# A graph kernel with two layer norms on one core: stages in a written-out order, other loads first, the last group's bias through TensorE

## The chip, the cores and the metric

One core of a Trainium2 chip runs the kernel. The metric is the device time of one execution in microseconds, lower is better; the program has one launch.

## The reference, cut to what matters

```python
def reference(x, adj, alpha_train, w, d, fc_in_w, fc_in_b, node_vec1, node_vec2, W, b):
    # x (16, 512, 128), adj (512, 512)
    def L0(x, adj_mx, alpha_train, w, d, fc_in_w, fc_in_b):
        h = einsum('bnd,ed->bne', x, fc_in_w) + fc_in_b
        alph = sigmoid(alpha_train)[:, None]
        w_eff = w * clip(d, 0, 1) @ w.T
        for _ in range(8):
            ax = einsum('nm,bmd->bnd', adj_mx, h)
            h = h + (alph * 0.5 * (ax - h) + h @ w_eff - h + x) / 8
        return h
    def L1(x, adj, node_vec1, node_vec2, W, b):
        adaptive = softmax(relu(node_vec1 @ node_vec2), axis=1)
        outputs = [x]
        for a in (adj, adj, adaptive):
            s = sum(a, axis=1)[None, :, None]
            outputs += [x * s, x * s * s]
        return concatenate(outputs, axis=2) @ W + b
    x = layernorm(x + L0(x, adj, ...))
    return layernorm(x + L1(x, adj, ...))
```

## The kernel before, in words

The eight steps of the first layer are one polynomial in a node matrix A (512 x 512, from adj and alpha) and a feature matrix C (128 x 128, from w and d). The kernel forms A2 = A A and A3 = A A2 once, and from the powers of C nine coefficient blocks R (3 x 3 blocks of 128 columns). For each of the 16 images it then takes y1 = x A^T and y2 = x A2^T ("y1", "y2", 12 products each, into the banks `left`), and multiplies y0, y1, y2 with R ("R", n, t: four row tiles of nine products, into `right_pair`). The images stand in five groups of 4, 4, 4, 2 and 2. For a group, Horner's last two steps with A3 are "O1" and "O2" (four tiles of twelve products). Then for each of the four row tiles u of the group: squares and their sum ("sq1", "ss1"), deviation ("sd1"), transposition on PE ("T"), the product with the centred W ("W", in halves of two images), and on it the second layer norm ("sq2", "ss2", "nr2") and the store.

Every float32 product that needs precision is taken in parts: an operand is split into a high part (ACT copies it to fp32r) and a low part (DVE or POOL subtracts), and `three` (lines 289 to 294) does high x high, high x low and low x high. So behind each result in PSUM stand an ACT copy and a DVE or POOL subtraction before PE can use it again. "AT" splits the transposed adjacency into A1T_hi and A1T_lo (line 401 on ACT, 654 on DVE, 570 on POOL for block 1), after "ATd" has put the diagonal in (648). "splitx" makes x_hi and x_lo (459, 589), "splitxT" y0T_hi and y0T_lo (466, 600), "As" and "Ah" the scaled adjacency U_hi and U_lo (415, 688, 420, 575). "C1", "C2", "C34", "C58" are powers of C on PE, "Rsum" their sums on DVE (708), `fc` (972, in the A2 stage) three products of fc_in_w with them, "RC" and "RClo" the finished R. "vec", "vback", "vecT", "gbias" carry the bias vector through the node powers, "soft", "softe", "softn" make the adaptive row sums, "wp" centres W. The DVE part of "W" (`mix`, 896 to 918) adds bias times deviation (line 910, once per image) and the two scaled column blocks (915); ACT scales the adaptive parts (519) and POOL adds them (621, 625).

Each engine runs its own program. Which stages an engine runs is a table at the end of its block, and the order is one list, ORDER, that all engines walk:

```python
def run(stages):
    for stage in ORDER:
        if stage[0] in stages:
            stages[stage[0]](*stage[1:])
```

So ORDER sets where a stage stands in each queue, and semaphores set when it may start. Before, ORDER is made of a written list FIRST, a function `second(g)` that gives every group the same pattern, a list LAST, and a few insertions (`spill`). SP issues the loads: alpha, x of image 0, the four blocks of adjT, x of image 1, the four blocks of adj, fc_in_w, its bias, xT and the rest. ACT's queue issues wT, d and alphaB (into gi_row) first.

Of the kernel before, what the change touches and what calls it, by code (L numbers as in the profile page):

```python
# [6 lines left out]
def graph_resnorm_kernel(nc, x, xT, adjP, adjT, alpha, alphaB, wT, dvec, fcw, bin_, nv1T, nv2, W, bout, out):  # L7
# [34 lines left out]
    with ctx:  # L42
# [100 lines left out]
        tail = pb("tail", [P, 512])  # L143
        A2_BANKS = [right[0][:, :], right[1][:, :], wide[:, 0, :], wide[:, 1, :]]
# [40 lines left out]
            sem, ("sq2_done", "ss2_step", "rt2_done", "nr2_step", "out_ready"))  # L185
        stored = [sem(f"stored{i}") for i in range(NT)]

        FIRST = [("ATd", 0), ("splitx", 0), ("ATd", 1), ("AT", 0), ("ATd", 2), ("AT", 1), ("ATd", 3), ("AT", 2),
                 ("AT", 3), ("gate",), ("wT",), ("splitx", 1), ("As", 0), ("As", 1), ("Ah", 0), ("y1", 0), ("C1",),
                 ("Ah", 1), ("As", 2), ("C2",), ("Ah", 2), ("As", 3), ("row",), ("y1", 1), ("C34",), ("Ah", 3),  # L190
                 ("Rsum", 1), ("Rsum", 2), ("C58",), ("Rsum", 3), ("Rsum", 4), ("Rsum", 5), ("Rsum", 6), ("Rsum", 7),
# [5 lines left out]
                 ("vec", 0), ("y2", 3), ("splitx", 5), ("vback", 0), ("R", 2, 0), ("vec", 1),  # L197
                 ("R", 2, 1), ("vback", 1), ("R", 2, 2), ("soft", 1), ("R", 2, 3), ("vec", 2), ("splitxT", 4),
                 ("R", 3, 0), ("softe", 1), ("vecT",), ("R", 3, 1), ("softn", 1), ("R", 3, 2), ("gbias",), ("y1", 4),
                 ("base", 0), ("base", 1), ("R", 3, 3), ("base", 2), ("base", 3)]  # L200
# [987 lines left out]
```

## Time and profile before

| what | value |
|---|---|
| median of 3 runs | 422.86 us (422.84 to 423.21) |
| the profiled execution | 423.32 us |
| its span on the core | 421.7 us |
| PE busy | 387.3 us (92%) |
| DVE, ACT, POOL busy | 239.3, 176.0, 147.0 us |
| DMA | 16.10 MB, mean 38 GB/s |
| chain that ended last | PE 74%, DVE 15%, ACT 5% |

The span is the time between the first and the last recorded event of one profiled execution; the device time has some 1.6 us around it. Busy time of PE is modelled and counts a product until its result is out, so products overlap in it; the distance between the starts of two products says more. Idle time of an engine counts only where another waits for it. In lists of waits, a wait is put down to the event that came last.

### The profile page before, as it was taken

What the parts mean: (1) busy time and instruction counts of PE and PEld (TensorE: products, weight loads), DVE (VectorE), ACT (ScalarE), POOL (GpSimd) and SP (SyncE); (2) the same over time, 40 slices, a digit from 0 to 9 for tenths busy, and PEclk for the clock granted to TensorE, in tenths of its full rate; (3) what the DMA queues carried; (4) which work ended last, traced back from release to release, by engine and by line L of the source; (5) the groups of instructions that cost most, each with busy time, mean ns of one, the idle gap of its engine ahead of it and who ended that gap; (6) DMA issues with size and microseconds to landing.
All of it is one profiled execution on the core that took longest, in us unless ns stands there. A gap on an engine that the chain in (4) does not pass through costs nothing.

```text
span 421.7 us, 6000 instructions
## 1 busy us (share of the span) xinstructions
PE 387.3 (92%) x2077; PEld 341.2 (81%) x2077; DVE 239.3 (57%) x692; ACT 176.0 (42%) x493; POOL 147.0 (35%) x163
## 2 busy tenths in 40 slices
PE   0999999899989999999999999999998999999940
PEld 0777988679768999998888999988888888999940
DVE  4696262444457566464265765552657565766785
ACT  3714433213155354553233554632424545345444
POOL 4523330313461253452511625525115443213331
PEclk9999999999999999999999999999999999999995
DMA  7901210101000001302000013010000001000001
GB/s 225 272 2 50 78 49 0 50 2 50 2 1 26 0 7 46 99 27 85 16 25 0 2 51 99 7 45 0 2 0 1 26 26 51 2 0 27 14 12 50
DMA packets 16373, 16.10 MB, mean 38 GB/s; under 512 B 1564, under 2 KB 11036, under 8 KB 16344
## 3 DMA queue, kind: packets, MB, share of 16 engines
q1 hardware_dynamic: 15912, 15.40, 11.9%
q8 instruction: 16, 0.26, 0.2%
q10 hardware_dynamic: 432, 0.33, 0.2%
q14 instruction: 13, 0.11, 0.1%
HBM read 11.53 MB, written 4.19 MB: 37 GB/s over the span
## 4 chain that ended last, share of the span: by engine, by line
PE 74%; DVE 15%; ACT 5%; issue 3%; DMA 2%; POOL 1%; SPq 0%; ACTq 0%; DVEq 0%; POOLq 0%
PE left L292 13%; PE left L294 13%; PE left L293 13%; PE right_pair L292 7%; PE right_pair L294 7%; PE right_pair L293 7%; PE wide L292 3%; PE wide L294 3%; PE wide L293 3%; DVE late L915 2%; DVE RF L708 2%; DMA Z<-in_adjT 2%; DVE late L910 1%; PE turn L1123 1%; PE tail L294 1%
## 5 line engine op out<-in xcount | busy, mean ns | idle before, releaser
L621 POOL TENSOR_TENSOR adapt<-adapt 128x256 f32<-128x256 f32 x32 | 23.6, 737 | 97.4 <-ACT adapt L519 97.4
L600 POOL TENSOR_TENSOR y0T_lo<-xt_in,y0T_hi 128x512 fp32r<-128x512 f32 x16 | 20.7, 1292 | 69.2 <-ACT y0T_hi L466 69.2
L292 PE MATMUL left<-A1T_hi,x_hi 128*128 128x512 f32 x64 | 26.6, 416 | 10.0 <-DVE A1T_lo L654 10.0
L519 ACT ACTIVATE adapt<-tail,a 128x256 f32<-128x256 f32 x60 | 25.0, 470 | 24.5 <-PE tail L294 24.5
L589 POOL TENSOR_TENSOR x_lo<-x_in,x_hi 128x512 fp32r<-128x512 f32 x16 | 21.0, 1315 | 38.6 <-ACT x_hi L459 38.5
L606 POOL TENSOR_TENSOR U_lo<-Z,U_hi 128x512 fp32r<-128x512 f32 (+1 forms) x20 | 21.4, 1070 | 34.1 <-ACT U_hi L489 34.1
L915 DVE SCALAR_TENSOR_TENSOR late<-wide,s,late 128x256 f32<-128x256 f32 x60 | 29.0, 484 | 2.1
L292 PE MATMUL left<-Z_hi,A3T_hi 128*128 128x512 f32 (+1 forms) x80 | 28.1, 352 | 1.6 <-DVE Z_lo L848 1.6
L292 PE MATMUL left<-U_hi,A3T_hi 128*128 128x512 f32 (+1 forms) x80 | 28.2, 353 | 0.0
L481 ACT ACTIVATE Z_hi<-right_pair 128x128 fp32r<-128x128 f32 x64 | 17.2, 269 | 26.2 <-PE right_pair L294 26.0
L294 PE MATMUL left<-Z_hi,A3T_lo 128*128 128x512 f32 (+1 forms) x80 | 28.0, 350 | 0.0
L293 PE MATMUL left<-Z_lo,A3T_hi 128*128 128x512 f32 (+1 forms) x80 | 28.0, 350 | 0.0
L293 PE MATMUL left<-U_lo,A3T_hi 128*128 128x512 f32 (+1 forms) x80 | 28.0, 349 | 0.0
L294 PE MATMUL left<-U_hi,A3T_lo 128*128 128x512 f32 (+1 forms) x80 | 28.0, 349 | 0.0
L543 ACT ACTIVATE late<-late,r 128x128 f32<-128x128 f32 x64 | 20.9, 392 | 16.5 <-DVE r L937 16.5
L845 DVE TENSOR_TENSOR Z<-right_pair,g_bias 128x128 f32<-128x128 f32 x48 | 13.9, 289 | 24.3 <-ACT Z L482 24.1
L292 PE MATMUL left<-A2T_hi,x_hi 128*128 128x512 f32 x64 | 25.4, 397 | 2.3 <-DVE Z L856 1.4
L625 POOL TENSOR_TENSOR late<-late,adapt 128x256 f32<-128x256 f32 x32 | 23.5, 735 | 9.8 <-DVE late L915 8.5
L835 DVE TENSOR_TENSOR y2T_lo<-left,y2T_hi 128x512 fp32r<-128x512 f32 x16 | 11.1, 692 | 27.8 <-ACT y2T_hi L471 27.8
L293 PE MATMUL left<-A1T_lo,x_hi 128*128 128x512 f32 x64 | 25.8, 403 | 0.0
L294 PE MATMUL left<-A1T_hi,x_lo 128*128 128x512 f32 x64 | 25.8, 402 | 0.0
L294 PE MATMUL left<-A2T_hi,x_lo 128*128 128x512 f32 x64 | 25.3, 395 | 0.0
(243 smaller groups left out, 1171.8 us busy)
## 6 DMA issues: line engine op xcount, KB each, us to landing
x_in<-in_x SPq DMA_DIRECT2D x16, 256.0 KB, 3.0
xt_in<-in_xT SPq DMA_DIRECT2D x16, 256.0 KB, 2.8
out<-late SPq DMA_DIRECT2D x12, 256.0 KB, 2.4
Z<-in_adjT SPq DMA_DIRECT2D x4, 256.0 KB, 6.8
late<-in_adjP SPq DMA_DIRECT2D x4, 256.0 KB, 6.9
out<-late SPq DMA_DIRECT2D x8, 128.0 KB, 1.8
gi_row<-in_alphaB ACTq DMA_DIRECT2D x1, 256.0 KB, 6.5
wp<-in_W SPq DMA_DIRECT2D x1, 192.0 KB, 5.7
```

Source lines behind the costliest of these rows:

```text
L292: pe.matmul(bank, weights[0], moving[0], start=first, stop=False)
L293: pe.matmul(bank, weights[0], moving[1], start=False, stop=False)
L294: return pe.matmul(bank, weights[1], moving[0], start=False, stop=last)
L481: nc.scalar.activation(Z2[0][:, t, b * D:(b + 1) * D], bank[:, 2 * D:3 * D], ACT.Copy)
L519: last = nc.scalar.activation(parts[:, m, :, :], tail_v[:, :, m * D:(m + 1) * D], ACT.Copy, scale=factor[:, u:u + 1])
L543: last = nc.scalar.activation(unit(outb, g, u)[:, b, :], unit(res, g, u)[:, b, :], ACT.Copy, scale=r2[:, u, b:b + 1])
L589: nc.gpsimd.tensor_tensor(xs[1][:, n % 2, :, :].rearrange("p t d -> p (t d)"), x_in[:, n % GB, :], f32(xs[0][:, n % 2, :, :].rearrange("p ...
L600: nc.gpsimd.tensor_tensor(yT[0][1][:, n % 2, :], xt_in[:, n % GB, :], f32(yT[0][0][:, n % 2, :]), ALU.subtract).then_inc(xts_low, 1)
L606: nc.gpsimd.tensor_tensor(U[1][:, t, 0:nb * D], flat(Z1[:, t, 0:nb, :]), f32(U[0][:, t, 0:nb * D]), ALU.subtract).then_inc(u_low, 1)
L621: nc.gpsimd.tensor_tensor(parts[:, 0, :, :], parts[:, 0, :, :], parts[:, 1, :, :], ALU.add).then_inc(adapt_sum, 1)
L625: nc.gpsimd.tensor_tensor(r, r, parts[:, 0, :, :], ALU.add).then_inc(res_full, 1)
L915: v.scalar_tensor_tensor(r, pair[:, :, n * D:(n + 1) * D], factor[:, u:u + 1], r, ALU.mult, ALU.add).then_inc(mixed, 1)
```

## The change

- ORDER is one written-out list of all stages, without `second`, FIRST, LAST and `spill`. The stages are the same, with one more, ("wpa",): POOL's additions to W, which were in "wp".
- Loads: ACT's queue issues x of image 0 and block 1 of adjT. SP issues alpha, blocks 0, 2 and 3 of adjT, wT, d, then x of image 1 and adj as before; alphaB (gi_row) comes behind fc_in_w's bias.
- x_lo of image 0 and the low half of block 1 of adjT are made by DVE; POOL made them before.
- PE starts with three products of zeros (128 x 512, float32) into `wide`; DVE clears their operand first.
- y1 of image 0 takes each block's high x high product as soon as the high half is there, one block ahead of the products with low halves.
- In the last group (L) the bias enters through PE: POOL writes two diagonal matrices of the deviations (`sd_diag`), and PE adds their product with bias_c to the W bank. ACT copies the plain column block out of PSUM (`plain`), and DVE adds the first scaled block to it; DVE's two bias additions for each unit are gone.
- A3(0) waits block by block, and the first R of a group waits until the O2 of the group before has read Z0.

```diff
-        FIRST = [("ATd", 0), ("splitx", 0), ("ATd", 1), ("AT", 0), ("ATd", 2), ("AT", 1), ("ATd", 3), ("AT", 2),
-                 ("AT", 3), ("gate",), ("wT",), ("splitx", 1), ("As", 0), ("As", 1), ("Ah", 0), ("y1", 0), ("C1",),
...
+        ORDER = [("splitx", 0), ("gate",), ("ATd", 0), ("ATd", 1), ("AT", 0), ("ATd", 2), ("AT", 1), ("ATd", 3),
+                 ("wT",), ("AT", 2), ("AT", 3), ("splitx", 1), ("As", 0), ("y1", 0), ("C1",), ("Ah", 0), ("Rsum", 1),
...
@@ SP
-            load_x(0)
-            for t in range(NT):
+            for t in (0, 2, 3):
                 load(t)
+            sp.dma_start(wT_in[:, 0, :], wT).then_inc(w_loaded, 16)
+            sp.dma_start(dcol[:, 0:1], dvec.rearrange("(p a) -> p a", a=1)).then_inc(d_loaded, 16)
             load_x(1)
...
+            sp.dma_start(gi_row[:, :], alphaB).then_inc(row_loaded, 16)
@@ ACT
-            for dst, src, loaded in (
-                    (wT_in[:, 0, :], wT, w_loaded),
-                    (dcol[:, 0:1], dvec.rearrange("(p a) -> p a", a=1), d_loaded),
-                    (gi_row[:, :], alphaB, row_loaded)):
-                act.dma_start(dst, src).then_inc(loaded, 16)
+            act.dma_start(x_in[:, 0, :], x_v[:, 0:1, :].squeeze(1)).then_inc(x_loaded[0], 16)
+            act.dma_start(AT[:, 1, :], adjT[:, 1, :]).then_inc(adjT_loaded[1], 16)
...
+                if g == L:
+                    nc.scalar.activation(plain[:, u % 2, :, :], MIX_BANKS[mix_set(g, u)][0][:, :, 0:D],
+                                         ACT.Copy).then_inc(plain_taken, 1)
@@ POOL
+            def deviation1(g, u):
+                if g == L:
+                    pool.wait_ge(sd1_step, NORM1 * (NT * g + u + 1))
+                    if u >= 2:
+                        pool.wait_ge(wide_made, w_at[("W", g, u - 2, 0)] + 1)
+                    for b in range(SIZES[g]):
+                        last = nc.gpsimd.tensor_scalar(sd_diag[:, u % 2, b, :], ident[:, :], sd[0][:, u, b:b + 1], None,
+                                                       ALU.mult)
+                    last.then_inc(diag_made, 1)
@@ DVE, mix
+                if g < L:
+                    for t in range(2):
+                        b = 2 * half + t
+                        last = v.scalar_tensor_tensor(unit(res, g, u)[:, b, :], bias_c[:, :], sd[0][:, u, b:b + 1],
+                                                      pair[:, t, 0:D], ALU.mult, ALU.add)
+                    last.then_inc(mixed, 1)
+                    dve.wait_ge(mixed, MIX * at + 1)
+                else:
+                    dve.wait_ge(plain_taken, u + 1)
+                v.scalar_tensor_tensor(r, pair[:, :, D:2 * D], s1[:, u:u + 1], r if g < L else plain[:, u % 2, :, :],
+                                       ALU.mult, ALU.add).then_inc(mixed, 1 if g < L else 2)
@@ PE
+            pe.wait_ge(idle_set, 1)
+            for _ in range(3):
+                pe.matmul(wide[:, 0, :], idle[:, 0:P], idle, start=True, stop=True)
...
+            def y_first():
+                bank = left[left_at[("y1", 0)] % 2][:, :]
+                pe.wait_ge(xs_high, 1)
+                for step in range(NT + 1):
+                    if step < NT:
+                        pe.wait_ge(at_high, step + 1)
+                        pe.matmul(bank, xs[0][:, 0, step, :], TA[0][0][:, step, :], start=step == 0, stop=False)
+                    if step == 0:
+                        continue
+                    kt = step - 1
+                    if kt == 0:
+                        pe.wait_ge(x0_low, 1)
+                    pe.matmul(bank, xs[1][:, 0, kt, :], TA[0][0][:, kt, :], start=False, stop=False)
+                    pe.wait_ge(at_low, kt + 1)
+                    last = pe.matmul(bank, xs[0][:, 0, kt, :], TA[0][1][:, kt, :], start=False, stop=kt == NT - 1)
+                last.then_inc(left_made, 1)
+                c1()
@@ PE, mix
-                    three(pe, pair[:, t, 0:PW], weights, [a[:, 0:PW] for a in WC], True, True)
+                    three(pe, pair[:, t, 0:PW], weights, [a[:, 0:PW] for a in WC], True, g < L)
...
+                if g == L:
+                    pe.wait_ge(diag_made, u + 1)
+                    for t in range(2):
+                        last = pe.matmul(pair[:, t, 0:D], sd_diag[:, u % 2, t, :], bias_c[:, :], start=False, stop=True)
```

The order on DVE at the start, where adjT (`Z` is its tile here) is split; before:

```order
L648 SCALAR_TENSOR_TENSOR Z<-ident,cog,Z 128x128 [waits gate_step,adjT_loaded0]
L648 SCALAR_TENSOR_TENSOR Z<-ident,cog,Z 128x128 [waits adjT_loaded1]
L654 TENSOR_TENSOR A1T_lo<-Z,A1T_hi 128x512 [waits at_high]
L648 SCALAR_TENSOR_TENSOR Z<-ident,cog,Z 128x128 [waits adjT_loaded2]
L648 SCALAR_TENSOR_TENSOR Z<-ident,cog,Z 128x128 [waits adjT_loaded3]
L654 TENSOR_TENSOR A1T_lo<-Z,A1T_hi 128x512 [waits at_high] x2
L658 RECIPROCAL gcol<-gi 128x4
L659 TENSOR_TENSOR gi<-gi 128x4
```

and of the change:

```order
L659 SCALAR_TENSOR_TENSOR Z<-ident,cog,Z 128x128 [waits gate_step,adjT_loaded0]
L659 SCALAR_TENSOR_TENSOR Z<-ident,cog,Z 128x128 [waits adjT_loaded1]
L664 TENSOR_TENSOR A1T_lo<-Z,A1T_hi 128x512 [waits at_high]
L659 SCALAR_TENSOR_TENSOR Z<-ident,cog,Z 128x128 [waits adjT_loaded2]
L664 TENSOR_TENSOR A1T_lo<-Z,A1T_hi 128x512 [waits at_high]
L659 SCALAR_TENSOR_TENSOR Z<-ident,cog,Z 128x128 [waits adjT_loaded3]
L683 TENSOR_REDUCE wTmean<-wp_more 128x1 [waits w_loaded]
L685 TENSOR_SCALAR dcol<-dcol 128x1 [waits d_loaded]
L687 TENSOR_SCALAR wTmean<-wTmean 128x1 [waits d_step]
L689 TENSOR_SCALAR wp_more<-wp_more,wTmean 128x128 [waits d_step]
L690 TENSOR_SCALAR wTs<-wp_more,dcol 128x128
L664 TENSOR_TENSOR A1T_lo<-Z,A1T_hi 128x512 [waits at_high] x2
```

Block 1's low half has come to DVE (x_lo of image 0 too, five rows ahead of the first shown), and the wT stage (wTmean to wTs) stands ahead of the last two low halves instead of behind them.

The order on PE from vback(0), the products with `fold`, to vec(1), the products with `Vs`; of each R stage its first and last product stand here. Before:

```order
L1025 MATMUL turn<-fold,hs 128x4 [waits v_rows]
L1025 MATMUL turn<-fold,hs 128x4 x3
L292 MATMUL right_pair<-R_hi,y0T_hi 128x384 [waits right_drained,left_drained,xts_low]
L294 MATMUL right_pair<-R_hi,y2T_lo 128x384
L1013 MATMUL wide<-A3T_hi,Vs 8x512 [waits p_low,v_step]
```

and of the change:

```order
L1055 MATMUL turn<-fold,hs 128x4 [waits v_rows]
L1055 MATMUL turn<-fold,hs 128x4 x3
L288 MATMUL right_pair<-R_hi,y0T_hi 128x384 [waits right_drained]
L290 MATMUL right_pair<-R_hi,y2T_lo 128x384
L1084 MATMUL tail<-hT_hi 128x512 [waits relu_done]
L288 MATMUL right_pair<-R_hi,y0T_hi 128x384 [waits right_drained]
L290 MATMUL right_pair<-R_hi,y2T_lo 128x384
L1043 MATMUL wide<-A3T_hi,Vs 8x512 [waits p_low,v_step]
```

A second R stage and a soft product now stand between the two.

The order on DVE near the end, from the mixing of unit 2 of the last group (`wide`) over that of unit 3 (`right_pair`); `ss` and `var` are ss2, `inv` to `r` are nr2. Before:

```order
L910 SCALAR_TENSOR_TENSOR late<-bias_c,sd,wide 128x128 [waits wide_made,sd1_step,out_ready]
L910 SCALAR_TENSOR_TENSOR late<-bias_c,sd,wide 128x128
L915 SCALAR_TENSOR_TENSOR late<-wide,s,late 128x256 [waits mixed] x2
L921 TENSOR_REDUCE ss<-hs 128x2 [waits sq2_done]
L923 SCALAR_TENSOR_TENSOR var<-var,ss 128x2 [waits ss2_step]
L930 RECIPROCAL inv<-root 128x2 [waits rt2_done]
L932 SCALAR_TENSOR_TENSOR quo<-var,inv 128x2 [waits nr2_step]
L935 TENSOR_TENSOR sd<-quo,root 128x2 [waits nr2_step]
L937 RECIPROCAL r<-sd 128x2 [waits nr2_step]
L910 SCALAR_TENSOR_TENSOR late<-bias_c,sd,right_pair 128x128 [waits wide_made,sd1_step,out_ready]
L910 SCALAR_TENSOR_TENSOR late<-bias_c,sd,right_pair 128x128
```

and of the change:

```order
L936 SCALAR_TENSOR_TENSOR late<-wide,s,RF 128x256 [waits wide_made,plain_taken,out_ready]
L939 SCALAR_TENSOR_TENSOR late<-wide,s,late 128x256 [waits mixed]
L945 TENSOR_REDUCE ss<-hs 128x2 [waits sq2_done]
L947 SCALAR_TENSOR_TENSOR var<-var,ss 128x2 [waits ss2_step]
L936 SCALAR_TENSOR_TENSOR late<-right_pair,s,RF 128x256 [waits wide_made,plain_taken,out_ready]
L939 SCALAR_TENSOR_TENSOR late<-right_pair,s,late 128x256 [waits mixed]
L945 TENSOR_REDUCE ss<-hs 128x2 [waits sq2_done]
L947 SCALAR_TENSOR_TENSOR var<-var,ss 128x2 [waits ss2_step]
L954 RECIPROCAL inv<-root 128x2 [waits rt2_done]
L956 SCALAR_TENSOR_TENSOR quo<-var,inv 128x2 [waits nr2_step]
L959 TENSOR_TENSOR sd<-quo,root 128x2 [waits nr2_step]
```

The bias additions are gone, and nr2 of unit 0 has moved from between the two mixings to behind them.

## Rows read from the trace of the kernel before

**Rows 1.** Timeline of the first 20 us: start, duration (us), engine, line, operation, xcount
```profile
7.89 0.35 DVE L648 SCALAR_TENSOR_TENSOR Z<-ident,cog,Z 128x128 f32<-128x128 f32 x1 [3.83 <-DMA Z<-in_adjT]
8.28 0.63 ACT L401 ACTIVATE A1T_hi<-Z 128x512 fp32r<-128x512 f32 x1 [2.69 <-DVE Z L648]
...
9.15 0.69 DVE L654 TENSOR_TENSOR A1T_lo<-Z,A1T_hi 128x512 fp32r<-128x512 f32 x1
...
9.97 1.28 POOL L570 TENSOR_TENSOR A1T_lo<-Z,A1T_hi 128x512 fp32r<-128x512 f32 x1 [3.05 <-ACT A1T_hi L401]
9.98 0.77 PE L292 MATMUL left<-A1T_hi,x_hi 128*128 128x512 f32 x1 [9.98 <-DVE A1T_lo L654]
...
13.18 0.45 PE L293 MATMUL left<-A1T_lo,x_hi 128*128 128x512 f32 x1
...
14.14 0.28 DVE L666 TENSOR_REDUCE wTmean<-wp_more 128x1 f32<-128x128 f32 x1
14.16 0.40 PE L294 MATMUL left<-A1T_hi,x_lo 128*128 128x512 f32 x1
...
15.53 0.58 PE L292 MATMUL left<-A1T_hi,x_hi 128*128 128x512 f32 x1
...
19.50 0.59 PE L292 MATMUL right_pair<-A1T_hi,U_hi 128*128 128x512 f32 x1
```

**Rows 2.** Waits of PE: whom it waited for, us in total, times, longest
```profile
PE right_pair L292 <- DVE hT_lo L893: 1.8, 1, 1.8
PE left L292 <- DVE Z_lo L848: 1.6, 2, 1.0
PE left L292 <- DVE Z L856: 1.4, 1, 1.4
PE turn L1123 <- DVE hT_lo L893: 1.3, 1, 1.3
PE wide L1013 <- DVE Vs L746: 1.1, 1, 1.1
PE wide L292 <- issue: 1.1, 1, 1.1
PE turn L1123 <- DVE hs L869: 1.0, 2, 0.5
PE left L292 <- DVE A2T_lo L698: 0.9, 1, 0.9
PE wide L292 <- ACT adapt L519: 0.8, 1, 0.8
```

**Rows 3.** Busy time of each engine from 400 to 410 us
```profile
core 0: us, PE busy (x) PEld busy (x) DVE busy (x) ACT busy (x) POOL busy (x), PEclk, DMA share, GB/s
400.00:410.00 10.00, 5.83 (x38) 5.24 (x36) 8.63 (x32) 3.91 (x13) 3.22 (x5) 1.00 0.04 13
```

**Rows 4.** Chain that ended last, up to 38 us: start, us, what
```profile
3.08 7.11 DMA Z<-in_adjT
...
10.22 1.19 DVE Z L648
...
36.77 0.47 PE left L292
```

**Rows 5.** Line 972, fc's first product: ns min/median/max, first and last start
```profile
L972 PE MATMUL turn<-Z,fcw_in x2: 590/592/594, 26.1 to 26.6; 128*128 128x512 f32 x2
```

**Rows 6.** Timeline of the last two mixings, 408 to 412 us
```profile
408.24 0.61 DVE L910 SCALAR_TENSOR_TENSOR late<-bias_c,sd,wide 128x128 f32<-128x128 f32 x2
...
408.81 0.72 POOL L621 TENSOR_TENSOR adapt<-adapt 128x256 f32<-128x256 f32 x1 [1.68 <-ACT adapt L519]
408.88 1.00 DVE L915 SCALAR_TENSOR_TENSOR late<-wide,s,late 128x256 f32<-128x256 f32 x2
...
411.75 0.61 DVE L910 SCALAR_TENSOR_TENSOR late<-bias_c,sd,right_pair 128x128 f32<-128x128 f32 x2
```

**Rows 7.** Line 708, first C power: ns min/median/max
```profile
L708 DVE SCALAR_TENSOR_TENSOR RF<-Z,identdt x7: 276/279/1384, 22.1 to 25.5; 128x128 f32<-128x128 f32 x7
```

**Rows 8.** Timeline of POOL at 22 us
```profile
22.50 1.45 POOL L575 TENSOR_TENSOR U_lo<-late,U_hi 128x512 fp32r<-128x512 f32 x1 [1.37 <-ACT U_hi L420]
```

More of the change, by code:

```diff
@@ L185, in graph_resnorm_kernel @@
             sem, ("sq2_done", "ss2_step", "rt2_done", "nr2_step", "out_ready"))
+        diag_made, plain_taken = map(sem, ("diag_made", "plain_taken"))
         stored = [sem(f"stored{i}") for i in range(NT)]
-        FIRST = [("ATd", 0), ("splitx", 0), ("ATd", 1), ("AT", 0), ("ATd", 2), ("AT", 1), ("ATd", 3), ("AT", 2),
-                 ("AT", 3), ("gate",), ("wT",), ("splitx", 1), ("As", 0), ("As", 1), ("Ah", 0), ("y1", 0), ("C1",),
-                 ("Ah", 1), ("As", 2), ("C2",), ("Ah", 2), ("As", 3), ("row",), ("y1", 1), ("C34",), ("Ah", 3),
-                 ("Rsum", 1), ("Rsum", 2), ("C58",), ("Rsum", 3), ("Rsum", 4), ("Rsum", 5), ("Rsum", 6), ("Rsum", 7),
[5 rows of a table removed]
[L197 to L200, printed above, removed]
@@ L252, in graph_resnorm_kernel @@
-        ORDER = FIRST + [stage for g in range(1, G) for stage in second(g)] + LAST
-        spill = [("W", 2, 3, 0), ("ss2", 2, 2), ("nr2", 2, 2), ("W", 2, 3, 1), ("sq2", 2, 3), ("ss2", 2, 3), ("nr2", 2, 3)]
-        ORDER[ORDER.index(("O1", 3, 1)):ORDER.index(("O1", 3, 1))] = spill[0:1]
-        ORDER[ORDER.index(("O1", 3, 2)):ORDER.index(("O1", 3, 2))] = spill[1:3]
-        ORDER[ORDER.index(("O1", 3, 3)):ORDER.index(("O1", 3, 3))] = spill[3:4]
-        ORDER[ORDER.index(("O2", 3, 0)):ORDER.index(("O2", 3, 0))] = spill[4:]
+        L = G - 1
@@ new lines, in graph_resnorm_kernel @@
+        ORDER = [("splitx", 0), ("gate",), ("ATd", 0), ("ATd", 1), ("AT", 0), ("ATd", 2), ("AT", 1), ("ATd", 3),
[6 rows of a table added]
+                 ("A3", 3), ("vec", 0), ("splitx", 3), ("R", 1, 1), ("vback", 0), ("R", 1, 2), ("soft", 1),
+                 ("R", 1, 3), ("vec", 1), ("y1", 2), ("y2", 2), ("vback", 1), ("softn", 0), ("splitx", 4), ("y1", 3),
+                 ("splitxT", 2), ("vec", 2), ("y2", 3), ("R", 2, 0), ("splitxT", 3), ("R", 2, 1), ("softe", 1),
+                 ("R", 2, 2), ("vecT",), ("R", 2, 3), ("y1", 4), ("R", 3, 0), ("soft", 2), ("softn", 1),
+                 ("splitxT", 4), ("gbias",), ("base", 0), ("R", 3, 1), ("R", 3, 2), ("base", 1), ("R", 3, 3),
[47 rows of a table added]
@@ L625, in mix @@
                 nc.gpsimd.tensor_tensor(r, r, parts[:, 0, :, :], ALU.add).then_inc(res_full, 1)
-            run({"AT": at_split, "Ah": a_split, "W": mix, "wp": wp_low, "splitx": split_x, "splitxT": split_xT,
-                 "O1": outer1, "base": base})
+            run({"Ah": a_split, "W": mix, "wpa": wp_add, "wp": wp_low, "splitx": split_x,
+                 "splitxT": split_xT, "O1": outer1, "base": base, "sd1": deviation1})
         @block.vector
@@ L632, in _ @@
             v = nc.vector
+            v.memset(idle, 0.0).then_inc(idle_set, 1)
             dve.wait_ge(ident_step, 2)
@@ L843, in inner @@
                 dve.wait_ge(right_copied, at + 1)
+                if g and b == 0:
+                    dve.wait_ge(left_drained, left_at[("O2", g - 1, t)] + 1)
                 if g:
@@ L1078, in stage @@
                     last.then_inc(left_made, 1)
[L1079 to L1080 removed]
+                    if n == 1 and i == 1:
+                        c34()
                 return stage
```

109 lines of the change are left out of this document (33 added, 76 removed), and 57 rows, old and new, of tables (FIRST, ORDER).

## The prediction

> **What bounds the kernel now.** I read the timeline of the first 20 us first, then PE's waits, then the last stretch engine by engine. The 16 images are fixed TensorE work, and PE works nearly all the time, so the span is PE's work, plus PE's idle time, plus what comes behind its last product. The reader is to see three things. Ahead of its first product PE stands still for 9.98 us [rows 1]. In the middle it waits little: 1.4 and 1.1 us (late set-up), 1.6, 1.1, 1.0 and 0.8 us (the passage to the two small groups), 0.9 us (ahead of y2 of image 0), and 1.8 and 1.3 us in the last group [rows 2]. At the end DVE is busy 8.63 of the 10 us from 400 to 410, PE only 5.83 [rows 3]: there DVE sets the end. So the start, some 9 us of waits and DVE's tail can be won, and the change of order has to be costed wait by wait.
>
> **1. The start.** The last block of adjT lands at 10.19 us (3.08 + 7.11), and its update on DVE then takes 1.19 us [rows 4], where the first took 0.35 [rows 1]. The difference stands beside POOL's low half of block 1 (9.97 to 11.25), which the change gives to DVE. Then come ACT's high half (0.63) and DVE's low half (0.69), and the last product of y1(0) begins at 14.16 [rows 1]. In the changed kernel gi_row (256 KB) and wT (64 KB) no longer stand ahead of adjT, and block 3 is the fourth issue on SP instead of the sixth. Between the update of block 0 at 7.89 and the landing of block 3 three blocks of 256 KB came in 2.3 us [rows 1, 4], 0.77 each, so 320 KB are 1.0 us; I take 0.9, with 0 and 1.2 as bounds. Block 3 then lands at 9.3. DVE has its update, 0.35; wT, which runs from 14.14 to about 15.1 [rows 1] and now stands ahead of the last two low halves, 1.0; and two low halves, 1.4. That is 12.05, and two products behind it make 12.5, where y1(0) ended at 14.4 (14.16 and one product of 0.245). C1 no longer waits for wT, so y1(1), begun at 15.53, begins at 12.5 + 0.4 = 12.9. Its x needs ACT behind the four high halves (9.3 + 0.35 + 2 x 0.63 = 10.9) and POOL (1.28): 12.2, just in time. A2 began 3.97 us behind y1(1) (19.50 - 15.53) [rows 1], so now at 16.9; to its end it took 16.4 us (36.77 less the wait of 0.9, less 19.50) [rows 1, 2, 4]: 33.3. y2(0), begun at 36.77, can follow at once if DVE is through with the C powers: **-3.5 us**. Bounds: -2.4 if a wait as now remains, -4.2 if the loads gain all they can. PE takes high halves alone while it waits; I count nothing for it, as DVE's low halves end last.
>
> The zero products: three of 512 columns with f32 operands, as fc's first, which is two records begun at 26.1 and 26.6 [rows 5], so 0.9 each and 1.8 at half the pace: some 5.4 us from about 1.1 us on. They are over at 6.5, before block 0 is split (8.9 now, 7.89 + 0.35 + 0.63; about 7.7 with the loads earlier). The clock: from 9.98 to 13.18 seven products took 3.20 us, 0.46 each, from 13.18 to 14.16 four took 0.98, 0.245 each [rows 1]. PE had done nothing before the slow ones; 512 columns are 0.43 at 1.2 GHz and 0.21 at 2.4, so these are the two levels. The zero products can thus save up to 7 x 0.21 = 1.5 us of PE's time. I count 0: even at the slow pace twelve products from 7.7 on end 0.7 us behind DVE at most. The cover is DVE's low halves; if they were gone it would be worth up to 1.5. The Trainium skill, "TensorE: Matmul & The Clock Gate", Part 1, has an idle array start at half clock until it has been kept busy; by that rule alone one would book the whole 1.5 us.
>
> **2. Late set-up.** vback(0) and vec(1) have one R stage between them on PE (nine products of 384 columns, at 0.245 for 512 some 1.6 us), and DVE's copies between them left a wait of 1.1 us [rows 2]. Now two R stages and a soft product stand there, which covers the chain of 2.7. The wait of 1.4 us for Z L856 [rows 2] came from DVE centring W behind POOL's additions to it, with the drain of O1(0,3) queued behind; in the new order "wpa" and "wp" stand ahead of O1(0,0), where two left banks give PE two stages of twelve products, 5.9 us. Both go: **-2.5 us**; bounds 0 and -2.5. Next late there is POOL's low half of W, needed only at the first W.
>
> **3. Passage to the small groups.** The waits of 1.6, 1.1, 1.0 and 0.8, 4.5 together [rows 2], come from DVE and ACT, which mix W between drains that PE needs. The new order spreads the R stages of images 14 and 15 between W and O2 of group 3, so that 3.2 us of R stand between W(3,0), W(3,1) and W(3,2), where a mixing takes 1.6 on DVE (0.61 + 1.00) [rows 6]. I take two thirds: **-3.0 us**; bounds 0 and -4.5.
>
> **4. Last group.** DVE loses two bias additions for each of four units, 0.61 us a pair [rows 6]: -2.5. Between the mixing of unit 2 (408.24) and of unit 3 (411.75) stand 3.5 us, of which 1.6 are mixing [rows 6]; the other 1.9 are ss2 and nr2 of unit 0. They move, ss2 of unit 1 (0.5) comes in: -1.4. T(4,2) moves ahead of O2(4,3), so that hT has 1.4 us more, where PE waited 1.3 [rows 2]: -1.2. Added, on the path once each: ACT's copy of 128x256 (0.63 for 128x512 is its upper bound, half of that its lower), +0.4; two f32 products of 128 columns on PE, a quarter of 0.9 each, +0.4; POOL's two diagonals, which no row shows, each between 0.35 (DVE's update, same shape [rows 1]) and 0.72 (POOL's addition of twice the width [rows 6]), 0.8 together and half hidden, +0.4. Together **-3.9 us**; bounds -1.5 and -5.5. The other units' additions lie beside DVE's queue.
>
> **5. New waits.** An order this long will open waits that the old profile can't show. I put in two of the smallest listed size, 0.8 [rows 2]: **+1.6 us**, bounds 0 and +5.4 (three of the largest, 1.8). The added wait of the first R of a group is for an O2 drain ahead of it in DVE's own queue, so nothing.
>
> **Sum.** -3.5 - 2.5 - 3.0 - 3.9 + 1.6 = -11.3. The profiled execution took 423.32 us (span 421.7), so 412.0; the median of the runs is 0.46 below it, so 411.6. Terms 1 and 4 look rather short than long to me (the wait of 0.9 and the stall of the update go for certain), so I say **411.0 us**.
>
> **The rivals.**
> *DVE locked out by POOL.* L708 is one operation seven times: median 279 ns, one took 1384 [rows 7], beside POOL's subtraction of 1.45 us [rows 8]. The new order puts this chain beside four subtractions instead of one and a multiplication, so two more stalls of 1.1, and it ends with fc with hardly 0.5 us to spare: +1.9 at the start. In the last group POOL gets eight more operations; if two of them stall DVE for 1.1, +2.2. Together 415.1. For it: the row. Against: DVE's mixing reads PSUM for one operand. The Trainium skill, "SBUF — State Buffer", section "SBUF: two separate sides", has the ports that the two share as an exclusive lock, where "the other fully blocks"; L708 agrees (1384 ns, about one subtraction in all).
> *All comes, no new wait.* -3.5 - 2.5 - 4.5 - 5.5 = -16.0, 406.9. Against: every wait has to go.
> *Slower: y0T_lo late.* POOL's split of xT no longer stands right behind the first R of the image before, but behind W's additions. POOL needs twice some 1.3 us for it [rows 1], with ACT's half between. If R(n,0) waited for it in 12 images, it decides from 11.3 / 12 = 0.95 us each; at 1.6 us each, 19 us, it gives 430. Against: in the written order 5 us of PE work and more stand between splitxT and its R.
> *The order does nothing:* waits only move, and the start is given back at fc: 422.9.
>
> **How the numbers follow.** Forecast case (408 to 414) 0.63; DVE locked out 0.18; all comes 0.11; slower 0.05; nothing 0.03. A measurement of this kernel tells 0.2% from no change. So faster 0.92, same 0.03, slower 0.05. The range leaves out these last two and the outer parts of the second and third: 405.5 to 417.5.
>
> **What would show it.** y2(0) starts between 32.5 and 35 (before 36.77); the first products are some 0.24 us apart from the start; no wait at vec(1) or at y2 of image 4; PE's waits between 320 and 395 are under 2 us together; no 3.5 us between the last two mixings. I am wrong if y2(0) still starts after 36, if waits appear in groups 1 and 2, where PE has none now, or if DVE's stalls beside POOL grow in the last 15 us.

## The result and the profile after

The changed kernel takes 408.67 us (median of 4 runs, 408.5 to 409.31) against 422.98 us: ratio 0.966, 95% interval 0.965 to 0.968. The profiled execution took 408.72 us with a span of 406.8 us, 14.9 us less than before. The forecast was 411.0.

First the page's line of PE: busy time, share of the span, instructions.

```profile
PE 391.2 (96%) x2099; PEld 344.1 (85%) x2099; DVE 236.9 (58%) x687; ACT 178.1 (44%) x497; POOL 150.2 (37%) x169
```

Its share is 96% instead of 92%. Its busy time is 3.9 us longer than before (387.3), while the zero products, from 1.44 to 5.74 us, take 4.3. PE's waits after, in the columns of [rows 2]:

```profile
PE wide L972 <- DVE hs L643: 1.4, 1, 1.4
PE left L1097 <- ACT A1T_hi L400: 1.3, 2, 1.1
PE right_pair L1192 <- POOL RF L622: 1.2, 1, 1.2
PE left L1105 <- DVE A1T_lo L664: 0.9, 1, 0.9
PE wide L288 <- issue: 0.8, 2, 0.5
PE right_pair L288 <- DVE Z_lo L867: 0.3, 1, 0.3
PE turn L1169 <- DVE hT_lo L912: 0.2, 1, 0.2
```

Between y2 of image 0 and the last group the waits of 1.4, 1.1 (Vs), 1.6, 1.0 (half of which lay in the last group) and 0.8 us [rows 2] are gone; the 0.8 us of "issue" and 0.3 us for Z_lo are what this view still lists outside the start and the end. The 1.4, 1.3 and 0.9 us stand ahead of or within y1 of image 0. At the end the waits of 1.8 and 1.3 us for hT_lo [rows 2] are gone but for 0.2; the only long one there is new, 1.2 us for POOL's diagonals.

The timeline of the start answers [rows 1] (start, duration, engine, line, operation):

```profile
5.71 0.61 DVE L659 SCALAR_TENSOR_TENSOR Z<-ident,cog,Z 128x128 f32<-128x128 f32 x2 [0.34 <-DMA Z<-in_adjT]
...
6.87 0.93 PE L1097 MATMUL left<-A1T_hi,x_hi 128*128 128x512 f32 x2 [1.13 <-ACT A1T_hi L400]
...
8.23 0.35 DVE L659 SCALAR_TENSOR_TENSOR Z<-ident,cog,Z 128x128 f32<-128x128 f32 x1
...
9.40 2.37 DVE L664 TENSOR_TENSOR A1T_lo<-Z,A1T_hi 128x512 fp32r<-128x512 f32 x2
...
9.85 1.37 POOL L589 TENSOR_TENSOR x_lo<-x_in,x_hi 128x512 fp32r<-128x512 f32 x1 [6.56 <-ACT x_hi L458]
...
11.82 0.50 PE L1105 MATMUL left<-A1T_lo,x_hi 128*128 128x512 f32 x1 [0.94 <-DVE A1T_lo L664]
...
16.27 0.59 PE L288 MATMUL right_pair<-A1T_hi,U_hi 128*128 128x512 f32 x1
```

The reader is to see five things. Block 0 of adjT is updated at 5.71, 2.2 us earlier than before (7.89 [rows 1]), and this is the last time that DVE waits for a load of adjT (0.34 us): the later blocks are there before DVE gets to them. Block 3 is updated at 8.23, 2.0 us earlier than before (10.22 [rows 4]), and in 0.35 us. PE's first real product comes at 6.87 instead of 9.98. DVE's last two low halves take 2.37 us together, though one alone is 0.69: POOL's x_lo of image 1 runs from 9.85 to 11.22 beside them. So y1 of image 0 ends with the product at 11.82, and A2 begins at 16.27 (19.50 before). y2 of image 0 then begins here:

```profile
32.45 0.39 PE L288 MATMUL left<-A2T_hi,x_hi 128*128 128x512 f32 x1
```

It was 36.77 [rows 4]. To see where the rest went, a second point helps, the first product of O2 of the last group, after and before:

```profile
379.86 0.28 PE L288 MATMUL left<-U_hi,A3T_hi 128*128 128x256 f32 x1
```

```profile
390.96 0.28 PE L292 MATMUL left<-U_hi,A3T_hi 128*128 128x256 f32 x1
```

The first of the two is of the kernel after, the second of the kernel before. So the 14.9 us of span are 4.3 up to y2 of image 0 (36.77 - 32.45), 6.8 from there to O2 of the last group (354.2 before, 347.4 after), and 3.8 from there to the end (30.7 before, 26.9 after).

### The profile page after: what moved, and what is told of

The parts are those of the page before. It is cut to its first block, busy times and chain, and to the rows that moved or that the text cites. A ratio compares the mean times of both kernels' runs of the same rounds, so it can differ in the third digit from the quotient of the medians.

```text
span 406.8 us, 6072 instructions
## 1 busy us (share of the span) xinstructions
PE 391.2 (96%) x2099; PEld 344.1 (85%) x2099; DVE 236.9 (58%) x687; ACT 178.1 (44%) x497; POOL 150.2 (37%) x169
## 4 chain that ended last, share of the span: by engine, by line
PE 88%; DVE 6%; ACT 2%; issue 1%; DMA 1%; POOLq 0%; SPq 0%; POOL 0%; ACTq 0%; DVEq 0%
PE left L288 14%; PE left L290 14%; PE left L289 14%; PE right_pair L288 9%; PE right_pair L290 8%; PE right_pair L289 8%; PE wide L288 4%; PE wide L290 4%; PE wide L289 4%; PE tail L290 2%; PE tail L289 2%; PE tail L288 2%; PE turn L1169 1%; DMA Z<-in_adjT 1%; ACT late L545 1%
## 5 line engine op out<-in xcount | busy, mean ns | idle before, releaser
L589 POOL TENSOR_TENSOR x_lo<-x_in,x_hi 128x512 fp32r<-128x512 f32 x15 | 19.5, 1301 | 55.7 <-ACT x_hi L458 55.6
L864 DVE TENSOR_TENSOR Z<-right_pair,g_bias 128x128 f32<-128x128 f32 x48 | 13.9, 290 | 32.2 <-ACT Z L481 31.7
L480 ACT ACTIVATE Z_hi<-right_pair 128x128 fp32r<-128x128 f32 x64 | 17.5, 273 | 30.8 <-PE right_pair L290 30.6
L852 DVE TENSOR_TENSOR y1T_lo<-left,y1T_hi 128x512 fp32r<-128x512 f32 x16 | 11.1, 691 | 27.4 <-ACT y1T_hi L470 27.4
L545 ACT ACTIVATE late<-late,r 128x128 f32<-128x128 f32 x64 | 20.7, 391 | 11.4 <-DVE r L961 11.3
L598 POOL TENSOR_TENSOR xt_in<-xt_in,gi_row 128x512 f32<-128x512 f32 x16 | 21.7, 1354 | 10.8 <-DVE gi_row L701 10.8
L289 PE MATMUL left<-A2T_lo,x_hi 128*128 128x512 f32 x64 | 25.3, 395 | 0.0
L288 PE MATMUL left<-A1T_hi,x_hi 128*128 128x512 f32 x60 | 24.2, 403 | 0.0
L290 PE MATMUL left<-A1T_hi,x_lo 128*128 128x512 f32 x60 | 23.7, 395 | 0.0
```

Of the source, the lines that this page charges most:

```text
L288: pe.matmul(bank, weights[0], moving[0], start=first, stop=False)
L289: pe.matmul(bank, weights[0], moving[1], start=False, stop=False)
L290: return pe.matmul(bank, weights[1], moving[0], start=False, stop=last)
L480: nc.scalar.activation(Z2[0][:, t, b * D:(b + 1) * D], bank[:, 2 * D:3 * D], ACT.Copy)
L545: last = nc.scalar.activation(unit(outb, g, u)[:, b, :], unit(res, g, u)[:, b, :], ACT.Copy, scale=r2[:, u, b:b + 1])
L589: nc.gpsimd.tensor_tensor(xs[1][:, n % 2, :, :].rearrange("p t d -> p (t d)"), x_in[:, n % GB, :], f32(xs[0][:, n % 2, :, :].rearrange("p ...
```

## The experiments

Each was timed beside the kernel before, whose median was 423.04 to 423.27 us there. The three right columns come from each one's profiled execution: the start of y2 of image 0, the time from there to O2 of the last group, and from there to the end of the span, in us.

| kernel | median us | ratio to before (95%) | y2(0) | middle | last part |
|---|---|---|---|---|---|
| before | 422.98 | 1 | 36.8 | 354.2 | 30.7 |
| the change | 408.67 | 0.966 (0.965 to 0.968) | 32.5 | 347.4 | 26.9 |
| e1 order only | 411.66 | 0.973 (0.972 to 0.975) | 36.1 | 347.5 | 26.8 |
| e2 all but the order | 422.89 | 1.000 (0.999 to 1.001) | 33.9 | 354.2 | 33.1 |
| e5 as e2, bias on DVE | 420.97 | 0.995 (0.994 to 0.997) | 34.2 | 354.0 | 30.8 |
| e3 change, bias on DVE | 408.74 | 0.966 (0.965 to 0.968) | 32.5 | 347.5 | 27.0 |
| e4 change, low halves on POOL | 409.03 | 0.967 (0.966 to 0.968) | 32.5 | 347.4 | 27.3 |
| e6 change, no zero products | 408.98 | 0.967 (0.966 to 0.968) | 32.6 | 347.4 | 27.0 |
| e7 change, loads as before | 410.70 | 0.971 (0.969 to 0.972) | 34.8 | 347.4 | 26.6 |
| e8 change, nr2 back | 410.42 | 0.970 (0.969 to 0.971) | 32.7 | 347.4 | 28.7 |
| e9 change, T back | 409.18 | 0.967 (0.965 to 0.968) | 32.6 | 347.5 | 27.0 |
| e10 change, x_lo(1) on DVE | 407.88 | 0.964 (0.963 to 0.965) | 31.4 | 347.6 | 26.9 |
| e11 change, last unit reworked | 409.51 | 0.968 (0.966 to 0.969) | 32.2 | 347.5 | 27.8 |
| e12 e10 and e11 | 408.62 | 0.965 (0.964 to 0.967) | 31.8 | 347.4 | 27.8 |

An interval is some 0.5 us to either side. The medians of e3, e4, e6 and e9 lie 0.1 to 0.5 us above that of the change and their ratios within 0.001 of its ratio; these runs can't tell them from the change.

**e1, the order alone.** The kernel before with

```diff
-        ORDER = FIRST + [stage for g in range(1, G) for stage in second(g)] + LAST
+        ORDER = [("splitx", 0), ("gate",), ("ATd", 0), ("ATd", 1), ("AT", 0), ("ATd", 2), ("AT", 1), ("ATd", 3),
...
+                if g and b == 0:
+                    dve.wait_ge(left_drained, left_at[("O2", g - 1, t)] + 1)
```

and POOL's "wpa" split off "wp".

> The kernel before with the new written-out order alone (with wpa split off wp and the wait on O2 that this order needs); loads, low halves, zero products and bias as before. Theory (the order removes the waits of the middle, the rest is start and tail): the middle gives its full 6.8 us, the order's part of the tail 1.5 to 2.5, the start up to 1, so 9.5 to 10.5 us faster than before, 412.5 to 413.5. Rival (the new order is made for the new start and opens waits without it): 416 or more, with waits of PE between 33 and 120 us.

It gave 11.4 us of the 14.3, more than expected: the whole middle, 6.7 us, the whole last part, 4.0, and 0.7 at the start. Of PE's waits in the last group, that of 1.3 us for hT_lo [rows 2] is down to 0.2 here, and that of 1.8 to 1.2.

**e2, all but the order.** The changed kernel with the order of before, ("wpa",) ahead of ("wp",).

> All other edits with the order as before. Theory: the waits between y2 of image 0 and the last group stay (6.5 us), the start gives 2.5 to 3.5, the bias through PE 1.3 in the last group, so 418 to 419.5. Rival (start and order overlap, one gives nothing without the other): the start gives under 1.5 us, 420.5 or more.

It gave nothing. The time is in the rival's range, but not for the rival's reason: the start gives 2.9 us, and the last part loses 2.4. Its waits of PE say why (columns as above):

```profile
PE wide L1202 <- POOL RF L632: 3.6, 2, 3.3
...
PE turn L986 <- DVE wTs L700: 1.6, 1, 1.6
...
PE left L298 <- DVE Z L885: 1.4, 1, 1.4
PE wide L1053 <- DVE Vs L773: 1.1, 1, 1.1
```

The middle's waits are those of before. At the start a wait of 1.6 us for wTs is left, because wT again stands behind the low halves. In the last group PE waits 3.6 us for the diagonals, in two waits, the longer of them 3.3. DVE, POOL and PE around the longest of these waits:

```profile
404.53 0.16 DVE L917 TENSOR_TENSOR sd<-quo,root 128x2 f32<-128x2 f32 x1
...
405.26 2.49 POOL L632 TENSOR_SCALAR RF<-ident,sd 128x128 f32<-128x128 f32 x4
...
406.50 1.11 PE L1202 MATMUL wide<-bias_c,RF 128*128 128x128 f32 x4 [3.28 <-POOL RF L632]
```

In that order the deviation of unit 2 stands on DVE behind the mixing of unit 1, which ends at 404.1, so it is there at 404.7; POOL takes it up behind its two additions, at 405.3, and PE waits until 406.5. With the bias on DVE, PE needed no deviation at all.

**e5, as e2 with the bias on DVE** (the diff of e3 below on top of e2).

> The order as before and the bias on DVE as before; loads, low halves, y1 of image 0 and zero products as changed. Theory (the start gives some 2.9 us in any order, and with the old order PE pays for the diagonals, which wait for deviations that stand late on DVE): 420.0 to 420.6, with y2 of image 0 at about 33.9 and the last 31 us as before. Rival (the start's gain is eaten by a later wait of the old order, the diagonals cost nothing): 422.5 to 423.

The last part is again that of before, 30.8 us, and y2(0) comes 2.5 us earlier: 2.1 us faster in all, a little less than the theory's range and far from the rival's. So the diagonals cost 2.3 us of last part in the old order, and the start gives somewhat less without the new order.

**e3, the bias on DVE in the changed kernel.**

```diff
-                if g == L:
-                    pe.wait_ge(diag_made, u + 1)
-                    for t in range(2):
-                        last = pe.matmul(pair[:, t, 0:D], sd_diag[:, u % 2, t, :], bias_c[:, :], start=False, stop=True)
...
+                for t in range(2):
+                    b = 2 * half + t
+                    last = v.scalar_tensor_tensor(unit(res, g, u)[:, b, :], bias_c[:, :], sd[0][:, u, b:b + 1],
+                                                  pair[:, t, 0:D], ALU.mult, ALU.add)
```

> The changed kernel with the last group's bias added by DVE again, all else as changed. Theory (DVE sets the end): DVE gets 2.5 us of additions back and loses the waits on ACT's copy, PE loses the diagonal products and its wait of 1.2 us for POOL, net 1 to 1.5 us slower than the change, 409.7 to 410.2. Rival (what the diagonals cost on POOL and PE is as much as DVE saves): within 0.4 us of 408.7, or faster.

The rival holds: in the new order the bias through PE is worth nothing that can be measured, 27.0 against 26.9 us of last part. DVE's mixing of unit 3, which begins here with the bias additions, shows what became of the 0.6 us that the change takes out of it:

```profile
397.70 0.59 DVE L926 SCALAR_TENSOR_TENSOR late<-bias_c,sd,right_pair 128x128 f32<-128x128 f32 x2
```

The two steps behind the additions end at 399.3, in the change at 399.1 (its rows stand with e11). In the change DVE has no additions, but stands idle for 0.64 us until ACT has copied the plain block. The work taken from DVE has become a wait for ACT of the same length. PE also waits as long in both: 1.2 us here, for hT_lo of unit 3, and 1.2 us in the change, for POOL.

**e4, two low halves on POOL again.** x_lo of image 0 and the low half of block 1.

> The changed kernel with x_lo of image 0 and the low half of block 1 of adjT on POOL again. Theory (POOL's subtraction stalls DVE's update of a later block for over 1 us, and y1 of image 0 ends with DVE's low halves): y2 of image 0 starts 0.8 to 1.5 us later, 409.5 to 410.2. Rival (the stall by x_lo of image 1, which is there already, hides it, or A2 is held by something later): under 0.4 us.

y2(0) starts within 0.1 us. POOL and DVE at the start:

```profile
7.56 1.28 POOL L573 TENSOR_TENSOR A1T_lo<-Z,A1T_hi 128x512 fp32r<-128x512 f32 x1 [2.10 <-ACT A1T_hi L401]
7.61 1.64 DVE L670 SCALAR_TENSOR_TENSOR Z<-ident,cog,Z 128x128 f32<-128x128 f32 x2
...
10.07 1.28 DVE L676 TENSOR_TENSOR A1T_lo<-Z,A1T_hi 128x512 fp32r<-128x512 f32 x2
...
10.77 1.72 POOL L600 TENSOR_TENSOR x_lo<-x_in,x_hi 128x512 fp32r<-128x512 f32 x1 [1.93 <-ACT x_hi L459]
```

The theory's stall is there: DVE's two updates take 1.64 us beside POOL's subtraction at 7.56. But as block 3 is later, POOL's x_lo of image 1 now starts at 10.77, 0.7 us into DVE's last two low halves. These take 1.28 instead of 2.37, and this time POOL's subtraction is the longer one, 1.72. One stall of some 1 us has taken the place of the other.

**e6, no zero products.**

```diff
-            pe.wait_ge(idle_set, 1)
-            for _ in range(3):
-                pe.matmul(wide[:, 0, :], idle[:, 0:P], idle, start=True, stop=True)
```

> The changed kernel without the three zero products. Theory of the prediction (y1 of image 0 ends with DVE's low halves, so TensorE's pace there is covered): the first products are 0.43 apart, y2 of image 0 starts within 0.5 us of 32.45, 408.7 to 409.2. Rival (the slow pace lies on the path, since the low halves of the last blocks are there by 11.8 and the products behind them are few): 1 to 1.5 us slower, 409.7 to 410.2.

PE's timeline in y1 of image 0:

```profile
8.83 0.63 PE L1093 MATMUL left<-A1T_hi,x_hi 128*128 128x512 f32 x1
9.26 0.63 PE L1099 MATMUL left<-A1T_hi,x_lo 128*128 128x512 f32 x1
...
10.38 0.39 PE L1099 MATMUL left<-A1T_hi,x_lo 128*128 128x512 f32 x1
10.61 0.39 PE L1101 MATMUL left<-A1T_lo,x_hi 128*128 128x512 f32 x1
...
11.92 0.51 PE L1101 MATMUL left<-A1T_lo,x_hi 128*128 128x512 f32 x1 [0.69 <-DVE A1T_lo L663]
```

Products are 0.43 us apart at 9 us and 0.23 from 10.4 on, and PE still waits 0.7 us for DVE's last low half; y2(0) moves by 0.1 us. The pace was covered, as forecast. The profile's granted clock reads 1.00 in both stretches (8.8 to 10.3 and 10.4 to 12.0), so it is the distance alone that shows the slow pace, after 8.8 us in which PE did nothing. The Trainium skill's rule in "TensorE: Matmul & The Clock Gate", Part 1, that an idle array starts slow, agrees with these rows; what it would have booked, 1.5 us, does not appear.

**e7, loads as before.** SP and ACT issue as in the kernel before.

> The changed kernel with all loads issued as before. Theory (block 3 of adjT lands some 1 us later, and wT, gi_row earlier; A2 follows): y2 of image 0 starts 0.9 to 1.8 us later, 409.6 to 410.5. Rival (DVE's low halves and the stall beside POOL set the end of y1 of image 0, not the landing): under 0.4 us.

The theory, and more: y2(0) 2.4 us later. DVE's updates of block 0 and block 3 and its last two low halves, which start at 5.71, 8.23 and 9.40 in the change:

```profile
8.08 0.35 DVE L660 SCALAR_TENSOR_TENSOR Z<-ident,cog,Z 128x128 f32<-128x128 f32 x1 [2.02 <-DMA Z<-in_adjT]
...
10.60 0.35 DVE L660 SCALAR_TENSOR_TENSOR Z<-ident,cog,Z 128x128 f32<-128x128 f32 x1
...
11.77 2.37 DVE L665 TENSOR_TENSOR A1T_lo<-Z,A1T_hi 128x512 fp32r<-128x512 f32 x2
```

All three are 2.4 us later. The whole delay is there at block 0 already, for whose landing DVE waits 2.0 us; from there on DVE's own queue is as long as in the change. So the new loads pay by their first block, not by their last.

**e8, nr2 of unit 0 back between the last two mixings.**

```diff
-                 ("sq2", 4, 1), ("ss2", 4, 1), ("W", 4, 3, 0),
+                 ("sq2", 4, 1), ("ss2", 4, 1), ("nr2", 4, 0), ("W", 4, 3, 0),
```

> The changed kernel with nr2 of unit 0 of the last group back between the mixings of units 2 and 3. Theory of the prediction (it holds DVE for some 1.4 us ahead of the last mixing): 1 to 1.6 us slower, 409.7 to 410.3. Rival (the last mixing waits for PE and ACT anyway, whose copy comes at 397.6 while DVE is free from 397.5 on): 0.3 to 0.8 us slower, since only a part of it outlasts that wait.

1.8 us of last part, 0.1 us of time beyond the theory's range. On DVE var (947) and nr2 (956, 961), then the mixing of unit 3, and POOL's addition beside them:

```profile
397.39 0.43 DVE L947 SCALAR_TENSOR_TENSOR var<-var,ss 128x2 f32<-128x2 f32 x1
...
397.88 0.72 POOL L635 TENSOR_TENSOR late<-late,adapt 128x256 f32<-128x256 f32 x1
397.93 0.69 DVE L956 SCALAR_TENSOR_TENSOR quo<-var,inv 128x2 f32<-128x2 f32 x1
...
398.85 0.17 DVE L961 RECIPROCAL r<-sd 128x2 f32<-128x2 f32 x1
...
400.15 0.48 DVE L936 SCALAR_TENSOR_TENSOR late<-right_pair,s,RF 128x256 f32<-128x256 f32 x1 [1.14 <-ACT RF L517]
```

nr2 runs to 399.0, ACT's two scalings, which stand behind it on ACT, follow, and only then ACT copies unit 3's block, for which DVE waits until 400.15. Both queues are held, not DVE alone. Some 0.5 us of it is one more stall beside POOL: the step at 397.93 has 128x2 elements and takes 0.16 us elsewhere, here 0.69, until POOL's addition of 397.88 is over (398.60).

**e9, T of unit 2 behind O2 of unit 3 again.**

> The changed kernel with the transposition of unit 2 of the last group behind O2 of unit 3 again, as in the order before. Theory of the prediction (hT of unit 2 then has 1.4 us less, and PE waits for it before W of unit 2): up to 1.2 us slower, 409.3 to 409.9. Rival (hT of unit 2 is in time anyway, because W of unit 1 stands between): under 0.3 us, 408.4 to 409.0.

The last part is 27.0 us against 26.9. The rival holds (the median, 409.18, lies between its range and the theory's, but the ratio is that of the change). Yet the wait of 1.3 us that the prediction put down to this transposition is not back: PE waits 0.2 us here, as in the change. The kernel before shows what stood ahead of hT:

```profile
401.89 0.20 ACT L533 ACTIVATE root<-var 128x2 f32<-128x2 f32 x1 [2.09 <-DVE var L923]
402.00 0.37 ACT L510 ACTIVATE hT_hi<-turn 128x256 fp32r<-128x256 f32 x1
...
402.98 0.41 PE L1123 MATMUL turn<-ident,hs 128*128 128x128 f32 x2 [1.32 <-DVE hT_lo L893]
```

ACT's copy of hT stood in ACT's queue behind the root of unit 3 of the group before ("ss2", 3, 3), for which ACT had waited 2.09 us. The new order has this stage further ahead, in front of "sq1" of unit 2, and e9 leaves it there. So it is the likely cause that this wait is gone; moving it back alone was not tried.

**e10, x_lo of image 1 on DVE too.**

```diff
             def split_x(n):
-                if n == 0:
-                    dve.wait_ge(xs_high, 1)
+                if n < 2:
+                    dve.wait_ge(xs_high, n + 1)
```

with the same condition on POOL and in the waits for it.

> The changed kernel with x_lo of image 1 on DVE too, so that POOL holds no subtraction beside DVE's last two low halves, which took 2.37 us for two of 0.69. Theory (the stall of 1 us beside POOL lies on the path to A2): y1 of image 1 starts 0.6 to 1 us earlier, 407.8 to 408.3. Rival (the C powers on DVE then hold y2 of image 0): y2 of image 0 starts within 0.3 us of 32.45, 408.4 to 408.8.

The theory. DVE's last two low halves, behind which x_lo now stands (10.66, 0.69 us), and PE's C1:

```profile
9.46 1.29 DVE L664 TENSOR_TENSOR A1T_lo<-Z,A1T_hi 128x512 fp32r<-128x512 f32 x2
...
11.14 0.59 PE L976 MATMUL turn<-wp_more,wTs 128*128 128x256 f32 x2
```

The two low halves take 1.29 us instead of 2.37, C1 starts at 11.14 instead of 12.16, y2(0) at 31.4. This is the fastest kernel of the study, 407.88 us, 0.964 of before. Its interval, 0.9625 to 0.9651, ends just below that of the change, 0.9653 to 0.9676, and each of its four times is below each of the change's; the trace shows the 1.0 us where it was expected.

**e11, the last unit reworked.** Its diagonals on DVE, and ACT scales its adaptive parts before it copies the plain block:

```diff
+                if g == L and u in (3,):
+                    for b in range(SIZES[g]):
+                        last = v.tensor_scalar(sd_diag[:, u % 2, b, :], ident[:, :], sd[0][:, u, b:b + 1], None,
+                                               ALU.mult)
```

> The changed kernel with the diagonals of the last unit made by DVE (two of 0.23 us instead of POOL's 1.2) and ACT scaling the adaptive parts of the last unit before it copies the plain block. Theory (PE's last wait of 1.2 us for POOL and POOL's late first addition hold the last mixing): 0.8 to 1.4 us faster, 407.3 to 407.9. Rival (the last stretch is a chain of norms on DVE and ACT that other units keep busy): under 0.4 us.

Both theories fall: the last part is 0.9 us longer. First the change (PE's diagonal products, DVE's ss2, ACT's root and copy, DVE's mixing of unit 3):

```profile
396.83 0.71 PE L1192 MATMUL right_pair<-bias_c,RF 128*128 128x128 f32 x4 [1.16 <-POOL RF L622]
397.06 0.43 DVE L947 SCALAR_TENSOR_TENSOR var<-var,ss 128x2 f32<-128x2 f32 x1
397.52 0.20 ACT L535 ACTIVATE root<-var 128x2 f32<-128x2 f32 x1 [0.95 <-DVE var L947]
...
397.63 0.36 ACT L517 ACTIVATE RF<-right_pair 128x256 f32<-128x256 f32 x1
...
398.13 0.48 DVE L936 SCALAR_TENSOR_TENSOR late<-right_pair,s,RF 128x256 f32<-128x256 f32 x1 [0.64 <-ACT RF L517]
...
398.65 0.48 DVE L939 SCALAR_TENSOR_TENSOR late<-right_pair,s,late 128x256 f32<-128x256 f32 x1
```

and then e11:

```profile
395.89 0.71 PE L1216 MATMUL right_pair<-bias_c,RF 128*128 128x128 f32 x4 [0.39 <-DVE RF L924]
...
396.98 0.72 POOL L647 TENSOR_TENSOR late<-late,adapt 128x256 f32<-128x256 f32 x1
397.11 0.61 DVE L966 SCALAR_TENSOR_TENSOR var<-var,ss 128x2 f32<-128x2 f32 x1
...
397.86 0.82 ACT L530 ACTIVATE adapt<-left,a 128x256 f32<-128x256 f32 x2
398.58 0.38 ACT L524 ACTIVATE RF<-right_pair 128x256 f32<-128x256 f32 x1
...
399.09 0.48 DVE L955 SCALAR_TENSOR_TENSOR late<-right_pair,s,RF 128x256 f32<-128x256 f32 x1 [1.37 <-ACT RF L524]
```

In e11 PE has its diagonals 0.9 us sooner, at 395.89 (0.2 us of this is a lead that this execution has from the start). But in both kernels ACT stands in its queue at the root of unit 1's norm, which waits for DVE's var. In the change that root starts at 397.52 and the copy behind it at 397.63, about when PE's last products end; PE's wait of 1.2 us lay beside it. In e11 var takes 0.61 us, until POOL's addition of 396.98 is over (397.70), where it takes 0.16 with no POOL operation beside it. ACT is free only at 397.86, and scales first, so the copy comes at 398.58 and the mixing 1 us later than in the change. The two halves of this edit were not tried one by one; by these rows the scaling ahead of the copy costs 0.7 us and the later var 0.2.

**e12, e10 and e11 together.**

> Both last edits together. If the start and the tail add up: 406.6 to 407.4. If one hides the other's gain: no better than the faster of the two alone.

The better start and the worse end are both there (31.8 and 27.8): 408.62, between the two. Both expectations took the new end for a gain, which it is not; what is left is that start and end add up.

## Why the prediction was right, point by point

- **Direction and size.** 408.67 lies in the range of 405.5 to 417.5 and 2.3 us below the forecast of 411.0. The claim that PE's own work is fixed and each wait can be priced by itself held: with the new order the middle is 347.4 to 347.6 us in every kernel, with the old one 354.0 to 354.2. The span fell by 14.9 us where the terms add up to 11.3: 2.9 of the 3.6 between are the middle, 0.8 the start.
- **Term 1, the start, -3.5: measured -4.3.** The mis-sized part is the loads, put at 0.9 us, and e7 puts them at 2.4 of y2(0). The step that failed is "Block 3 then lands at 9.3": the price of the loads was read off the last block, by the bytes ahead of it. In the change DVE waits last for block 0, which comes 2.4 us earlier than in e7, and is through with the update of block 3 at 8.58. The low halves on DVE were held to save a stall: they do (0.35 instead of 1.19 us), but another arises (2.37 for two halves), and e4 measures nothing. That C1 no longer waits for wT holds; without the new order PE waits 1.6 us for it (e2).
- **The zero products, 0: right**, by the cover that was named, DVE's last low half (e6).
- **Term 2, -2.5: right**; both waits, 1.4 and 1.1 us, are gone, and e1 shows that the order alone does it.
- **Term 3, -3.0: right for what the list of waits shows, and term 5, +1.6: too cautious.** Of the 4.5 us of the passage 0.5 lay in the last group; the other waits between 300 us and O2 of the last group, 4.0 us, are down to 0.8. Elsewhere in the middle one new wait came, 0.3 us. The allowance for waits that an old profile can't show was hardly needed here. The middle gave 6.8 us, though, and PE's listed waits in it fell only from 6.5 to 1.1. The view counts a wait from the end of the product before, 0.39 us long where the next can follow after 0.23, so a wait costs PE up to 0.16 us more than it shows. For four waits fewer that is 0.6 us at most of the 1.4 left over; where the rest went is open.
- **Term 4, -3.9: the sum right (-3.8), its parts wrong.** The step that failed is "DVE loses two bias additions for each of four units: -2.5" against +1.2 for what is added: together -1.3, and e3 measures 0, since DVE waits for ACT's copy as long as the additions took. T of unit 2, -1.2, is also 0 (e9), although its wait is gone. nr2, -1.4, is -1.8 (e8), by holding ACT as well as DVE. The other 2 us of the order's 4.0 (e1) lie in moves of the last group that were not tried one by one; PE's waits for hT_lo, 3.1 us in all before and 1.4 in e1, are where they show. That the sum fits is luck: two parts that gave nothing made up for moves that had no term.
- **The rivals.** DVE is locked out by POOL, as [rows 7, 8] showed, and at the start, the place named. Of the first C powers one takes 1.38 us, as before, and of the later ones one takes 1.18 where none did before; but they do not hold y2(0), since ACT has R_hi done at 30.1, before PE has A2. The stall that counts stands in the low halves. In the last group, where the rival had 2.2 us more of it, the stalls did not grow: DVE's steps of 128x2 elements exceed their usual length by 2.0 us in all before and by 1.1 after. So the time of that rival did not come. The Trainium skill's rule ("SBUF — State Buffer", section "SBUF: two separate sides") of an exclusive lock agrees with 2.37 against 1.29 us for the same two instructions (e10). y0T_lo was never late.
- **The signs.** y2(0) starts at 32.45, at the lower edge of the 32.5 to 35 named; products follow one another after 0.23 us from the first ones on; the waits at vec(1) and at y2 of image 4 are gone; PE's waits between 320 and 395 us are 1.1 us in all; and 2.5 us stand between the last two mixings.
